# A cross-attention and mixture-of-experts kernel: three turning banks instead of two and a small one, `xn` directly behind the max, and batch work of ScalarE and VectorE moved between steps

## The chip, the cores and the metric

One core of one Trainium2 chip. The metric is the device time of the kernel in microseconds (us); less is better. TensorE, VectorE (DVE), ScalarE (ACT), GpSimd (POOL) and SyncE (SP) each run their own queue of instructions in order and wait for one another by semaphores.

## The reference

Per batch of 16: 512 queries and 1,601 context rows of width 256, all in fp32. Layer norm, one head of attention with a mask, layer norm with gamma and beta, a residual; then layer norm again and a mixture of 8 experts: each token goes to the expert of its highest gate, at the next free one of its 1,024 places (slots by a cumulative sum), through relu(x w1 + b1) w2 + b2, and is scaled by its gate.

```python
def _L0_xattn_ref(queries, keys, values, mask, Wq, bq, Wk, bk, Wv, bv, ln_gamma, ln_beta):
    Q = queries @ Wq + bq
    K = keys @ Wk + bk
    V = values @ Wv + bv
    scores = jnp.einsum('bik,bjk->bij', Q, K) / SCALE
    scores = jnp.where(mask == 0, -jnp.inf, scores)
    probs = jax.nn.softmax(scores, axis=-1)
    context = jnp.einsum('bij,bjk->bik', probs, V)
    ...
    return normed * ln_gamma + ln_beta
...
x = x + _L0_xattn_ref(_layernorm(x, axis=-1), ctx_1024, ctx_1024, mask_BxSxS2_ik1, ...)
x = x + _L0_ffn_ref(_layernorm(x, axis=-1), ...)
```

## The kernel before, in words

**Tiles and steps.** A query tile is 128 rows; a batch has `QT` = 4 tiles, so there are `NT` = 64. The attention phase is a software pipeline written out by hand: `step(at)` exists once per engine and is run for t = -4 to 68. `at.batch` is t // 4 and `at.quarter`, in the code `r`, is t % 4. In step t an engine works on the scores of tile t, the probabilities of tile t - 1, the value product and layer norm of tile t - 2, and the residual row, second layer norm `xn` (tile `xn2`) and router logits of tile t - 3. The work of a whole batch ahead (b + 1) is spread over r: token statistics and normalisation at r = 0 (`token_stats`, `token_moments`, `token_shift`, `tokens_norm`), the turning of the normalised tokens and `ctxT_high(0)`/`ctxT_low(0)` at r = 1, the product with the merged weight (`qk_product`, `qk_high`, `qk_low`) and `ctxT_high(1)`/`ctxT_low(1)` at r = 2, bias sums (`kb_sum`, L617 to L620) at r = 3.

**Precision by two parts.** Every fp32 product is three fp32r matmuls, `three` (L926): high by high, high by low, low by high. So what TensorE writes into a bank is read twice: ScalarE copies it as the high part (`evac`, L513, with `turn_evac`), then VectorE subtracts that to get the low part (`low`, L649, with `turn_low`). The context's low parts are made by GpSimd (`low_part`, L439 to L449), those of its transposed copy by VectorE (`ctxT_low`, L697). GpSimd also multiplies the normalised tokens by `kbias` at r = 2 (L479).

**PSUM.** Eight banks: four hold the scores, one (`outp`) the attention output, two (`turn0`, `turn1`) rotate through the groups of `turn_groups` (L123), and one (`small`) serves the value product, `places` and `logits` in the order of `small_groups` (L141). A group waits in `turn_bank` (L901) until the group two places before it in the list `TURNS` has been read; in `small` each waits for the one before it (`small_free`, L917). In a step the order of `TURNS` is `attn`, four chunks of `probs`, then `xn` twice (r = 1) or `qk` twice (r = 2), then `xn2`.

**TensorE's order in a step** (L1030): scores in four chunks, with the turning of `attn` (L1022) behind the first and the turning of a chunk of `probs` (L973) behind each; then `attend` over the 13 context blocks in pieces, with token turnings, the value product (L1047), `qk_product`, `places`, the turning of `xn2` (L1077) and the logits (L1085) between them.

**ScalarE's order** (L570): high part of `attn`, high parts of the four chunks with the two mask pieces (`mask_prep`) behind the second and third, then batch work, the exponential (L599), high parts of `qk`, the copy of `xn2`, `tokens_norm` at r = 0, `ctxT_high(0)` at r = 1, bias sums at r = 3, the scaling of `attn` (L624), the copy of the logits.

**VectorE's order** (L703): reciprocal, low part of `attn`, low parts of the chunks with the row (`row`, L726) behind the first and token statistics between, then the max with scale and mask (L767), `negmax` (L777), at r = 0 the token moments, `value` (L783), at r = 1 the low parts of the tokens, `xn2` (L793), statistics of `value` and `shiftx` (L694), `scaled` (L805), `ctxT_low` and `qk_low`, and `places` at r = 3.

**GpSimd's order** (L451): power for `xn2`'s deviation (L456), power for the tokens at r = 0 (L460), residual plus beta (L468), power for `value` (L472), the product with `kbias` at r = 2, indirect DMAs of finished rows, and `low_part`.

Of the kernel before, what the change touches and what calls it, by code (L numbers as in the profile page):

```python
# [28 lines left out]
P = 128  # L29
# [9 lines left out]
CH = 512  # L39
# [83 lines left out]
def turn_groups(t):  # L123
# [17 lines left out]
def small_groups(t):  # L141

    out = []
    if tile_ok(t - 2):
        out.append(("value", t - 2))
    if batch_ok(t // QT - 1) and t % QT == QT - 1:
        out.append(("places", t // QT - 1))
    if tile_ok(t - 3):
        out.append(("logits", t - 3))
    return out  # L150


SETUP_TURNS = [("setup", 0, 0), ("setup", 0, 1), ("product", 0, 0)]
SPLIT_KINDS = ("product", "probs", "attn", "xn", "qk")
TURNS = SETUP_TURNS + [g for t in range(FIRST_STEP, LAST_STEP + 1) for g in turn_groups(t)]
TURN_NO = {g: n for n, g in enumerate(TURNS)}
SPLITS = {g: n for n, g in enumerate(g for g in TURNS if g[0] in SPLIT_KINDS)}
SETUP_SMALL = [("setup", 0)]
READ_BY_ACT = ("logits",)
SMALLS = SETUP_SMALL + [g for t in range(FIRST_STEP, LAST_STEP + 1) for g in small_groups(t)]  # L160
SMALL_NO = {g: n for n, g in enumerate(SMALLS)}
SMALL_READ = {g: n for n, g in enumerate(g for g in SMALLS if g[0] not in READ_BY_ACT)}

# [22 lines left out]
def attention(nc, dram, keep):  # L186

    with ExitStack() as ctx:
# [98 lines left out]
        turn = [ctx.enter_context(nc.psum_tensor(f"turn{n}", [P, CH], F32)) for n in range(2)]  # L287
        outp = ctx.enter_context(nc.psum_tensor("outp", [P, CH], F32))
        small = ctx.enter_context(nc.psum_tensor("small", [P, CH], F32))
# [3 lines left out]
        for name in ("consts wqk_in weights_in wv_hi_set wv_lo_set bcast_in blank_set blanks_out "  # L293
                     "turn_full turn_evac turn_low small_full small_read logits_read setup_done "
# [32 lines left out]
        def _(sp):  # L327
# [28 lines left out]
            def step(at):  # L356
# [8 lines left out]
                if tile_ok(t + 1):  # L365
                    if t == -1:
                        sp.wait_ge(S["small_full"], 1)
# [50 lines left out]
        def _(pool):  # L418
# [32 lines left out]
            def step(at):  # L451
# [21 lines left out]
                if batch_ok(b + 1) and r == 2:  # L473

                    pool.wait_ge(S["turn_full"], at.count(nth(TURN_NO, ("xn", b + 1, 1), t, QT)))
                    if t == FIRST_STEP + 2:
                        pool.wait_ge(S["small_read"], 1)
# [32 lines left out]
        def _(act):  # L510
# [7 lines left out]
            def ctxT_high(at, par, k):  # L518

                act.wait_ge(ctxT_in[k], at.count(lambda t: 16 * (t // QT + 2)))  # L520
                a.activation(ctxT_hi[par][:, k, :], ctxT_raw[par][:, k, :], ACT.Copy) \
                    .then_inc(S["ctxT_hi_done"], 1)
# [12 lines left out]
            def qk_high(at, m):  # L535
                g = ("qk", at.batch + 1, m)
                evac(at, g, at.t, QT, qkT_hi[(at.batch + 1) % 2][:, m, :], turn[TURN_NO[g] % 2][:],
# [905 lines left out]
```

## Time and profile before

| | |
|---|---|
| median of 3 runs | 1,329.32 us (1,329.22 to 1,332.1) |
| the profiled execution | 1,326.39 us, its span 1,324.6 us |
| TensorE busy | 1,245.1 us (94%) |
| VectorE busy | 982.6 us (74%) |
| ScalarE busy | 755.8 us (57%) |
| GpSimd busy | 564.8 us (43%) |
| granted TensorE clock | 0.983 of full speed in the mean |

Busy shares are of the span; times in rows are microseconds from its start. A row of the order of time gives start, duration, engine, line, operation and tiles, then how many instructions are merged in it, and in brackets the idle time ahead of it with the instruction that ended it. An engine can take up its next instruction about 0.1 us before the row of the last one ends, so distances of starts are a little shorter than durations. PE is TensorE. The tile `room` holds the tokens of a batch here, `xn` is `xn2`, `ctxT_lo_raw` is the place of `ctxT_lo` before it is overwritten.

### The profile page before, as it was taken

The numbers are of one execution on the slowest core, as the hardware profiler recorded it, in microseconds if no ns is written. First come the engines' busy times: TensorE is split into PE (matmuls) and PEld (weight loads), VectorE is DVE, ScalarE is ACT, GpSimd is POOL, SyncE is SP. The second block draws the span as 40 slices with busy tenths as digits, with TensorE's granted clock in tenths as the row PEclk, the third lists the DMA queues.
The fourth block names the chain that finished last, engine by engine and source line by source line (L and its number), as shares of the span: only waits on it lengthen the run. The fifth ranks groups of instructions, "written<-read, shape, count | busy, mean of one in ns | idle before, by whom it ended". The sixth has DMA issues, their size and how long they took to land.

```text
span 1324.6 us, 23693 instructions
## 1 busy us (share of the span) xinstructions
PE 1245.1 (94%) x8625; PEld 1156.1 (87%) x8625; DVE 982.6 (74%) x2360; ACT 755.8 (57%) x1415; POOL 564.8 (43%) x548
## 2 busy tenths in 40 slices
PE   5999999999999999999999999995699999999997
PEld 4899899899998989989899898994599999999996
DVE  4677787877878778787787877865577777677774
ACT  5676766767667676676766767653143333334331
POOL 3333344443454434544345443433253364255342
PEclk9999999999999999999999999997799999999999
DMA  7776634536345353443534435340312331232200
GB/s 247 247 241 198 208 132 155 178 119 203 134 158 174 123 200 129 165 169 128 197 124 170 161 132 178 105 143 20 144 66 72 115 107 54 90 114 78 74 29 13
DMA packets 96964, 181.93 MB, mean 137 GB/s; under 512 B 8880, under 2 KB 76822, under 8 KB 96720
## 3 DMA queue, kind: packets, MB, share of 16 engines
q1 hardware_dynamic: 90704, 166.31, 37.2%
q0 software_dynamic: 6144, 14.09, 2.8%
q8 instruction: 70, 1.15, 0.4%
q14 instruction: 46, 0.38, 0.1%
HBM read 149.38 MB, written 33.82 MB: 138 GB/s over the span
## 4 chain that ended last, share of the span: by engine, by line
PE 59%; DVE 26%; ACT 8%; issue 4%; POOL 2%; DMA 1%; SPq 0%; POOLq 0%; DVEq 0%; ACTq 0%
DVE probs L767 6%; PE turn L981 5%; PE hps L1340 4%; PE hps L1341 4%; PE acc L1340 4%; PE hps L1342 4%; PE acc L1341 4%; PE acc L1342 4%; PE scores L927 4%; PE scores L929 4%; PE scores L928 4%; ACT probsT_hi L516 3%; DVE over L857 3%; PE outp L929 3%; PE outp L927 3%
## 5 line engine op out<-in xcount | busy, mean ns | idle before, releaser
L927 PE MATMUL outp<-ctx_hi,probsT_hi 128*128 128x256 f32 (+1 forms) x832 | 245.1, 295 | 0.0
L929 PE MATMUL outp<-ctx_hi,probsT_lo 128*128 128x256 f32 (+1 forms) x832 | 233.6, 281 | 0.0
L928 PE MATMUL outp<-ctx_lo,probsT_hi 128*128 128x256 f32 (+1 forms) x832 | 233.1, 280 | 0.0
L1254 ACT ACTIVATE hid_hi<-hid 128x512 fp32r<-128x512 f32 x128 | 81.0, 633 | 237.9 <-DVE hid L1302 237.9
L927 PE MATMUL scores<-ctxT_hi,qkT_hi 128*128 128x402 f32 x512 | 199.4, 389 | 4.6 <-DVE qkT_lo L655 2.5
L653 DVE TENSOR_TENSOR probsT_lo<-turn,probsT_hi 128x512 fp32r<-128x512 f32 (+1 forms) x256 | 149.9, 586 | 57.7 <-ACT probsT_hi L516 55.5
L928 PE MATMUL scores<-ctxT_lo,qkT_hi 128*128 128x402 f32 x512 | 178.1, 348 | 0.0
L929 PE MATMUL scores<-ctxT_hi,qkT_lo 128*128 128x402 f32 x512 | 178.0, 348 | 0.0
L516 ACT ACTIVATE probsT_hi<-turn 128x512 fp32r<-128x512 f32 (+1 forms) x256 | 131.3, 513 | 75.1 <-PE turn L981 66.1
L456 POOL TENSOR_TENSOR row<-ve,halves 128x1 f32<-128x1 f32 x64 | 35.9, 561 | 292.3 <-DVE ve L753 292.2
L1302 DVE TENSOR_SCALAR hid<-hps,room 128x512 f32<-128x512 f32 x128 | 95.7, 748 | 87.1 <-PE hps L1342 86.8
L927 PEld LDWEIGHTS outp<-ctx_hi,probsT_hi 128*128 128x128 f32 (+1 forms) x832 | 156.8, 188 | 2.9
L928 PEld LDWEIGHTS outp<-ctx_lo,probsT_hi 128*128 128x128 f32 (+1 forms) x832 | 157.0, 189 | 0.7
L929 PEld LDWEIGHTS outp<-ctx_hi,probsT_lo 128*128 128x128 f32 (+1 forms) x832 | 156.4, 188 | 0.0
L599 ACT ACTIVATE probs<-probs,negmax 128x1608 f32<-128x1608 f32 x64 | 105.0, 1640 | 84.0 <-DVE negmax L777 84.0
L1340 PE MATMUL acc<-ctx_hi,hid_hi 128*128 128x256 f32 x512 | 147.0, 287 | 1.1 <-DVE hid_lo L1307 1.1
L1341 PE MATMUL acc<-ctx_lo,hid_hi 128*128 128x256 f32 x512 | 144.2, 282 | 0.0
L1342 PE MATMUL acc<-ctx_hi,hid_lo 128*128 128x256 f32 x512 | 143.6, 281 | 0.0
L981 PE MATMUL turn<-ident,probs 128*128 128x128 f32 (+1 forms) x832 | 134.3, 275 | 6.0 <-DVE attnT_lo L653 3.7
L547 ACT ACTIVATE mask_neg<-mask_in,masked 128x804 bf16<-128x804 uint32 (+1 forms) x128 | 122.3, 957 | 0.0
L767 DVE CUSTOM_DVE_ANT_0 probs<-scores,mask_neg 128x1608 f32<-128x1608 f32 x64 | 116.7, 1823 | 3.0 <-PE scores L929 3.0
L444 POOL TENSOR_TENSOR ctx_lo<-ctx_lo_raw,ctx_hi 128x768 fp32r<-128x768 f32 (+2 forms) x48 | 116.1, 2419 | 3.1 <-ACT ctx_hi L530 2.5
(160 smaller groups left out, 3235.3 us busy)
## 6 DMA issues: line engine op xcount, KB each, us to landing
mask_in<-in_mask_BxSxS_ik SPq DMA_DIRECT2D x64, 800.5 KB, 4.5
ctxT_lo_raw<-in_ctx_1024T SPq DMA_DIRECT2D x32, 804.0 KB, 7.4
room<-in_L_ffn_w SPq DMA_DIRECT2D x16, 1024.0 KB, 5.6
ctx_lo_raw<-in_ctx SPq DMA_DIRECT2D x16, 640.0 KB, 7.5
slots<-blank SPq DMA_DIRECT2D x8, 1040.0 KB, 9.4
rows<-slots SPq DMA_DIRECT2D x16, 520.0 KB, 3.4
room<-in_x SPq DMA_DIRECT2D x16, 512.0 KB, 9.2
ctx_lo_raw<-in_ctx SPq DMA_DIRECT2D x16, 512.0 KB
```

The lines of the kernel that those rows point to most:

```text
L444: last = g.tensor_tensor(out=ctx_lo[par][:, j0:full, :], in0=ctx_raw[par][:, j0:full, :], in1=ctx_hi[par][:, j0:full, :].bitcast(F32), op= ...
L516: a.activation(out, in_, kw.pop("func", ACT.Copy), **kw).then_inc(S["turn_evac"], 1)
L547: made = a.activation(mask_neg[:, k0:k1], mask_in[:, k0:k1].bitcast(U32), ACT.Relu, bias=masked[:], scale=-MASKED)
L653: ins = TT(out=out, in0=psum, in1=hi.bitcast(F32), op=ALU.subtract)
L767: v.tensor_tensor_reduce(out=probs[:].rearrange("p (c w) -> p c w", c=NC), in0=scores[:, :, 0:CW], in1=mask_neg[:].rearrange("p (c w) -> p ...
L927: mm(out, w_hi, m_hi, start=first, stop=False)
L928: mm(out, w_hi, m_lo, start=False, stop=False)
L929: return mm(out, w_lo, m_hi, start=False, stop=last)
L981: last = nc.tensor.transpose(bank[0:n, o:o + P], probs[:, j * P:j * P + n], ident[:])
L1340: mm(out, w_hi, m_hi, start=first, stop=False)
L1341: mm(out, w_hi, m_lo, start=False, stop=False)
L1342: return mm(out, w_lo, m_hi, start=False, stop=last)
```

## The change

- `small` is gone; there are three turning banks, and `biases` (setup), `value`, `places` and `logits` become groups of the one rotation. A group waits for the group three places before it. ScalarE's reads count in `EVACS`, VectorE's in `SPLITS`.
- On TensorE the value product stands directly behind the last chunk, both token turnings behind it, and the first four blocks of `attend` are one piece.
- On VectorE `xn2` is computed directly behind `negmax`, then `value`, then the token moments; `ctxT_low(0)` moves from r = 1 to r = 2, ahead of `qk_low(0)`, and `ctxT_low(1)` stands between the two `qk_low`.
- On ScalarE the tokens are normalised in halves: two tiles at the end of r = 0, one each behind the first two chunks of r = 1. Bias sums likewise: two at the end of r = 3, two in r = 0. `ctxT_high(0)` is done by halves of its columns, the first at the end of r = 1, the second ahead of `ctxT_high(1)` in r = 2.

```diff
@@ turn_groups
+    if tile_ok(t - 2):
+        out.append(("value", t - 2, 0))
     if batch_ok(b):
         if r == 1:
             out += [("xn", b, 0), ("xn", b, 1)]
         if r == 2:
             out += [("qk", b, 0), ("qk", b, 1)]
+    if batch_ok(b - 2) and r == 3:
+        out.append(("places", b - 2, 0))
     if tile_ok(t - 3):
-        out.append(("xn2", t - 3, 0))
+        out += [("xn2", t - 3, 0), ("logits", t - 3, 0)]
...
+BANKS = 3
+SETUP_TURNS = [("setup", 0, 0), ("setup", 0, 1), ("product", 0, 0), ("biases", 0, 0)]
+READ_BY_DVE = ("product", "biases", "probs", "attn", "xn", "qk", "value", "places")
+NOT_BY_ACT = ("biases", "value", "places")
...
+SPLITS = {g: n for n, g in enumerate(g for g in TURNS if g[0] in READ_BY_DVE)}
+EVACS = {g: n for n, g in enumerate(g for g in TURNS if g[0] not in NOT_BY_ACT)}
@@ ScalarE
-            def ctxT_high(at, par, k):
+            def ctxT_high(at, par, k, k0=0, k1=SKP):
...
-            def tokens_norm(at):
-
-                act.wait_ge(S["shift_set"], at.count(lambda t: t // QT + 2))
-                for i in range(QT):
-                    xi = xb[(at.batch + 1) % 2][:, i, :]
+            def norm_tokens(at, tiles):
+
+                of = at.batch + 1
+                act.wait_ge(S["shift_set"], of + 1)
+                for i in tiles:
+                    xi = xb[of % 2][:, i, :]
                     last = a.activation(xi, xi, ACT.Identity, bias=shiftx[:, i:i + 1], scale=rstdx[:, i:i + 1])
-                last.then_inc(S["xnorm_done"], 1)
+                if i == QT - 1:
+                    last.then_inc(S["xnorm_done"], 1)
+
+            def kb_sums(of, tiles):
+
+                act.wait_ge(S["kb_prod_set"], of + 1)
+                for i in tiles:
+                    xi = xb[of % 2][:, i, :]
+                    a.activation(xi, xi, ACT.Copy, accum_out=kb_sum[:, i:i + 1]).then_inc(S["kb_sum_set"], 1)
...
                     if tile_ok(t) and c in (1, 2):
                         mask_prep(at, c - 1)
+                    if batch_ok(b + 1) and r == 1 and b >= 0 and c in (0, 1):
+                        norm_tokens(at, (2 + c,))
+                    if batch_ok(b) and r == 0 and c in (0, 1):
+                        kb_sums(b, (2 + c,))
...
                 if batch_ok(b + 1) and r == 2:
+                    ctxT_high(at, (b + 1) % 2, 0, SKP // 2, SKP)
                     ctxT_high(at, (b + 1) % 2, 1)
...
                 if batch_ok(b + 1) and r == 0 and t > FIRST_STEP:
-                    tokens_norm(at)
+                    norm_tokens(at, (0, 1))
                 if batch_ok(b + 1) and r == 1:
-                    ctxT_high(at, (b + 1) % 2, 0)
+                    ctxT_high(at, (b + 1) % 2, 0, 0, SKP // 2)
                 if batch_ok(b + 1) and r == 3:
-                    act.wait_ge(S["kb_prod_set"], at.count(lambda t: t // QT + 2))
-                    for i in range(QT):
-                        xi = xb[(b + 1) % 2][:, i, :]
-                        a.activation(xi, xi, ACT.Copy, accum_out=kb_sum[:, i:i + 1]).then_inc(S["kb_sum_set"], 1)
+                    kb_sums(b + 1, (0, 1))
@@ VectorE
-                if stats:
-                    token_moments(at)
-                if tile_ok(t - 2):
-                    dve.wait_ge(S["small_full"], at.count(nth(SMALL_NO, ("value", t - 2), t)))
-                    TT(out=value[:], in0=small[:, D:2 * D], in1=bv_all[:], op=ALU.add).then_inc(S["small_read"], 1)
-                if batch_ok(b + 1) and r == 1:
-                    for k in range(KT):
-                        g = ("xn", b + 1, k)
-                        low(at, g, t, QT, xnT_lo[:, k, :], turn[TURN_NO[g] % 2][:], xnT_hi[:, k, :])
                 if tile_ok(t - 3):
                     k, i = (t - 3) // QT % 2, (t - 3) % QT
...
                     TS(xn2[:], row[k][:, i, 0:D], mv2[:, 0:1], row[k][:, i, D + 1:D + 2], ALU.subtract, ALU.mult) \
                         .then_inc(S["xn2_done"], 1)
                 if tile_ok(t - 2):
+                    g = ("value", t - 2, 0)
+                    dve.wait_ge(S["turn_full"], at.count(nth(TURN_NO, g, t)))
+                    TT(out=value[:], in0=turn[TURN_NO[g] % BANKS][:, 0:D], in1=bv_all[:], op=ALU.add) \
+                        .then_inc(S["turn_low"], 1)
+                if stats:
+                    token_moments(at)
+                if batch_ok(b + 1) and r == 1:
+                    for k in range(KT):
+                        g = ("xn", b + 1, k)
+                        low(at, g, t, QT, xnT_lo[:, k, :], turn[TURN_NO[g] % BANKS][:], xnT_hi[:, k, :])
...
-                if batch_ok(b + 1) and r == 1:
+                if batch_ok(b + 1) and r == 2:
                     ctxT_low(at, (b + 1) % 2, 0)
-                if batch_ok(b + 1) and r == 2:
+                    qk_low(at, 0)
                     ctxT_low(at, (b + 1) % 2, 1)
-                    qk_low(at, 0)
                     qk_low(at, 1)
@@ TensorE
+                if tile_ok(t - 2):
+                    value_product(at)
                 if batch_ok(b + 1) and r == 1:
                     xn_turn(at, 0)
-                if tile_ok(t - 1):
-                    attend(at, 0, 2)
-                if batch_ok(b + 1) and r == 1:
                     xn_turn(at, 1)
                 if tile_ok(t - 1):
-                    attend(at, 2, 4)
-                if tile_ok(t - 2):
...
+                    attend(at, 0, 4)
```

`value_product` holds the six matmuls that stood there before, into `turn_bank(at, ("value", t - 2, 0), t, 1)`. `places` and `logits` take their banks by `turn_bank` too, and in the setup the merged weight is made in the third bank and the bias products in the first.

## Rows read from the trace of the kernel before

**Rows 1.** Waits of TensorE: who waited for whom, us in total, times, longest

```profile
PE turn L1081 <- DVE xn L793: 13.4, 16, 2.0
PE turn L1027 <- ACT attn L624: 8.8, 16, 0.6
PE turn L1008 <- DVE probsT_lo L653: 4.8, 15, 0.7
...
PE turn L1081 <- DVE qkT_lo L655: 2.2, 14, 0.2
```

**Rows 2.** Order of time, TensorE, steps 0 to 3 of an inner batch

```profile
406.66 0.44 PE L1027 MATMUL turn<-ident,attn 128*128 128x128 f32 x2
...
408.86 0.66 PE L981 MATMUL turn<-ident,probs 128*128 128x128 f32 x4 [0.23 <-DVE attnT_lo L653]
...
420.84 0.44 PE L1027 MATMUL turn<-ident,attn 128*128 128x128 f32 x2 [0.59 <-ACT attn L624]
...
426.30 0.63 PE L1008 MATMUL turn<-ident,room 128*128 128x128 f32 x4 [0.31 <-DVE probsT_lo L653]
...
433.24 0.43 PE L927 MATMUL scores<-ctxT_hi,qkT_hi 128*128 128x402 f32 x1
...
449.66 0.38 PE L1027 MATMUL turn<-ident,attn 128*128 128x128 f32 x2
```

**Rows 3.** Order of time, ScalarE, the same batch

```profile
404.55 0.40 ACT L620 ACTIVATE room<-room 128x256 f32<-128x256 f32 x1
...
409.56 0.60 ACT L516 ACTIVATE probsT_hi<-turn 128x512 fp32r<-128x512 f32 x1 [1.39 <-PE turn L981]
410.05 0.95 ACT L547 ACTIVATE mask_neg<-mask_in,masked 128x804 bf16<-128x804 uint32 x1
411.10 0.60 ACT L516 ACTIVATE probsT_hi<-turn 128x512 fp32r<-128x512 f32 x1
...
418.35 2.08 ACT L557 ACTIVATE room<-room,shiftx,rstdx 128x256 f32<-128x256 f32 x4 [0.29 <-DVE shiftx L694]
...
423.29 0.60 ACT L516 ACTIVATE probsT_hi<-turn 128x512 fp32r<-128x512 f32 x1 [0.94 <-PE turn L981]
...
442.48 1.64 ACT L599 ACTIVATE probs<-probs,negmax 128x1608 f32<-128x1608 f32 x1 [1.04 <-DVE negmax L777]
```

**Rows 4.** Order of time, VectorE, behind the max of step 0

```profile
416.41 0.42 DVE L783 TENSOR_TENSOR value<-small,bv_all 128x256 f32<-128x256 f32 x1
416.74 0.40 DVE L793 TENSOR_SCALAR xn<-row,mv 128x256 f32<-128x256 f32 x1
...
417.63 0.69 DVE L694 SCALAR_TENSOR_TENSOR shiftx<-mvx,rstdx 128x4 f32<-128x4 f32 x1
```

**Rows 5.** Order of time, GpSimd and VectorE in step 1, and VectorE in step 3

```profile
421.90 2.43 POOL L444 TENSOR_TENSOR ctx_lo<-ctx_lo_raw,ctx_hi 128x1024 fp32r<-128x1024 f32 x1
...
422.99 1.63 DVE L726 SCALAR_TENSOR_TENSOR row<-scaled,rstd,xres 128x256 f32<-128x256 f32 x1
...
451.84 0.48 DVE L726 SCALAR_TENSOR_TENSOR row<-scaled,rstd,xres 128x256 f32<-128x256 f32 x1
```

**Rows 6.** Order of time, GpSimd and VectorE: the setup, step 1 of batch 0, step 2

```profile
16.47 2.36 POOL L479 TENSOR_TENSOR room<-room,kbias 128x1024 f32<-128x1024 f32 x1 [0.72 <-PE turn L1008]
...
47.06 0.74 POOL L468 TENSOR_TENSOR xres<-xres,beta_all 128x256 f32<-128x256 f32 x1 [9.77 <-DMA xres<-in_x]
...
47.16 2.33 DVE L700 TENSOR_TENSOR ctxT_lo<-ctxT_lo_raw,ctxT_hi 128x1608 fp32r<-128x1608 f32 x1 [2.04 <-ACT ctxT_hi L521]
...
444.15 1.83 DVE L700 TENSOR_TENSOR ctxT_lo<-ctxT_lo_raw,ctxT_hi 128x1608 fp32r<-128x1608 f32 x1
...
444.61 3.63 POOL L479 TENSOR_TENSOR room<-room,kbias 128x1024 f32<-128x1024 f32 x1
...
445.89 0.74 DVE L655 SCALAR_TENSOR_TENSOR qkT_lo<-turn,qbias,qkT_hi 128x512 fp32r<-128x512 f32 x1
...
447.38 0.75 DVE L655 SCALAR_TENSOR_TENSOR qkT_lo<-turn,qbias,qkT_hi 128x512 fp32r<-128x512 f32 x1 [0.74 <-ACT qkT_hi L516]
```

More of the change, by code:

```diff
@@ L649, in low @@
             def low(at, group, t0, per, out, psum, hi, bias=None):
-                dve.wait_ge(S["turn_evac"], at.count(nth(TURN_NO, group, t0, per)))
+                dve.wait_ge(S["turn_evac"], at.count(nth(EVACS, group, t0, per)))
                 if bias is None:
@@ L823, in router @@
                 if part == 0:
-                    dve.wait_ge(S["logits_read"], at.count(lambda t: t - 3))
+                    dve.wait_ge(S["turn_evac"], at.count(nth(EVACS, ("logits", at.t - 4, 0), at.t)))
                     v.tensor_reduce(best[:], logits[:], AX.X, ALU.max).then_inc(S["best_set"], 1)
@@ L1009, in xn_turn, with value_product @@
                 last.then_inc(S["turn_full"], 1)
+            def value_product(at):
+                t = at.t
+                if t == 2:
+                    pe.wait_ge(S["weights_in"], 32)
+                    pe.wait_ge(S["wv_lo_set"], 1)
+                pe.wait_ge(S["turn_low"], at.count(nth(SPLITS, ("attn", t - 2, 0), t)))
+                bank = turn_bank(at, ("value", t - 2, 0), t, 1)
+                for k in range(KT):
+                    last = three(bank[:, 0:D], attnT_hi[:, k, :], attnT_lo[:, k, :],
+                                 wv_hi[:, k, :], wv_lo[:, k, :], k == 0, k == KT - 1)
+                last.then_inc(S["turn_full"], 1)
             def qk_product(at, m):
@@ L1038, in step @@
                         probs_turn(at, c)
+                if tile_ok(t - 2):
+                    value_product(at)
                 if batch_ok(b + 1) and r == 1:
                     xn_turn(at, 0)
-                if tile_ok(t - 1):
-                    attend(at, 0, 2)
-                if batch_ok(b + 1) and r == 1:
                     xn_turn(at, 1)
                 if tile_ok(t - 1):
-                    attend(at, 2, 4)
-                if tile_ok(t - 2):
-                    if t == 2:
-                        pe.wait_ge(S["weights_in"], 32)
-                        pe.wait_ge(S["wv_lo_set"], 1)
-                    pe.wait_ge(S["turn_low"], at.count(nth(SPLITS, ("attn", t - 2, 0), t)))
-                    small_free(at, ("value", t - 2), t)
-                    for k in range(KT):
-                        last = three(small[:, D:2 * D], attnT_hi[:, k, :], attnT_lo[:, k, :],
-                                     wv_hi[:, k, :], wv_lo[:, k, :], k == 0, k == KT - 1)
-                    last.then_inc(S["small_full"], 1)
+                    attend(at, 0, 4)
                 if batch_ok(b + 1) and r == 2:
@@ L1085, in step @@
                 if tile_ok(t - 3):
-                    pe.wait_ge(S["turn_evac"], at.count(nth(TURN_NO, ("xn2", t - 3, 0), t)))
-                    small_free(at, ("logits", t - 3), t)
+                    pe.wait_ge(S["turn_evac"], at.count(nth(EVACS, ("xn2", t - 3, 0), t)))
+                    bank = turn_bank(at, ("logits", t - 3, 0), t, 1)
                     for k in range(KT):
-                        last = mm(small[:, 0:EXPERTS], xn2T[:, k, :], wg[:, k, :], start=(k == 0), stop=(k == KT - 1))
-                    last.then_inc(S["small_full"], 1)
+                        last = mm(bank[:, 0:EXPERTS], xn2T[:, k, :], wg[:, k, :], start=(k == 0), stop=(k == KT - 1))
+                    last.then_inc(S["turn_full"], 1)
             ATTENTION.run(pe, step)
```

113 lines of the change are left out of this document (45 added, 68 removed).

## The prediction

> **What bounds the kernel now.** The page comes first: TensorE's line of tenths is full over the attention phase, which ends near 900 us, and over the expert phase behind it, which isn't touched. So time can only come from TensorE's idle gaps or go into new ones. The list of waits names the gaps [rows 1]: 13.4 us before the turning of `xn` (16 times), 8.8 us before the turning of `attn` (16), 4.8 us before that of the next batch's tokens (15), 2.2 us where the turning of `xn` lacks a bank (14). With 0.23 us per batch before the second chunk of probabilities [rows 2] that is some 33 us, 2 us in each of 16 batches. A batch is four steps; I call them 0 to 3 by quarter. Then I read one inner batch in order of time, engine by engine. The working below is in the clock of that batch; 14 inner batches (1 to 14) repeat it, the first and the last are taken apart. In step 1 the turning of `attn` starts at 420.84, step 2 starts at 433.24, and in step 3 that turning starts at 449.66 [rows 2]. What moves these three moments moves the end.
>
> **First term, from the max of step 0 to 420.84.** Today TensorE turns the second chunk at 408.86, behind VectorE's low part of `attn`, which holds the bank; ScalarE copies it at 409.56 and the third at 411.10 [rows 2, 3]. With three banks that wait goes. In step 1 the second chunk is copied 2.45 behind the turning of `attn` (423.29 less 420.84); in step 0 that turning is at 406.66, and some 0.15 earlier with two bias sums (0.40 each) fewer ahead of `attn`'s scaling. So the second copy comes at 408.97. Behind it stand 0.5 for itself, the mask piece (0.95, 0.85 to the next issue) and one of the moved bias sums (0.40): the third copy comes at 410.72, 0.38 earlier, and VectorE's low parts and its max with it. Behind the max, `xn` (0.32 to the next issue) and `value` (0.33) now run before the token moments, so variance, GpSimd's power and `shiftx` come 0.65 later against the max [rows 4]. Then ScalarE normalises two tiles instead of four before it scales `attn`: four take 2.08, 1.98 to the next issue, two 0.99 [rows 3]. Sum: -0.38 + 0.65 - 0.99 = **-0.73**. In between, TensorE's waits for `xn` and the second chunk vanish, but it then stands longer at the turning of `attn`; they count only so far as this chain shortens. Bounds: -0.3 (the max isn't earlier) to -1.2 (it comes as early as TensorE could).
>
> **Second term, from there to 433.24.** The value product now stands directly behind the last chunk and takes the bank of the second, hence needs VectorE's low part of it. Ahead of that on VectorE is the addition of the row (L726). It takes 1.63 here and 0.48 in step 3, as GpSimd's subtraction of 2.43, issued 1.1 before it, is still running [rows 5]. Today nobody needs that low part so soon: TensorE's next turning starts 5.46 behind the turning of `attn`, after a wait of 0.31 for the third chunk [rows 2]. Measured from `shiftx`'s end (418.32), GpSimd's subtraction is issued 3.58 later; the row is issued 4.67 later today and 4.67 - 0.99 = 3.68 after the change. So GpSimd stays first, by 0.1, and the row is held almost for the whole 2.43. With `attn` turned at 420.11 and GpSimd at 422.15 (2.04 behind it), the row ends at 4.7 and the low part at 5.4, where TensorE wants it at 4.9. Value product 0.72 (six matmuls); meanwhile the next low part: 5.4 + 0.33 + 0.69, so the first token turning comes at 6.45. Today 6.94 remain from that turning on; after it 6.45 + 6.94 - 0.72 - 0.09 (a change of operand fewer) = 12.58 against 12.40: **+0.18**. The two normalisations moved into this step (0.5 each) delay its third and fourth copies by 0.3, behind the same hold. Bounds: -0.37 (row not held) to +0.5.
>
> **Third term, from there to 449.66.** It makes the sum. `ctxT_low(0)` moves from the end of step 1, where VectorE idled, into step 2, ahead of `qk_low(0)`; `ctxT_low(1)` comes between the two `qk_low`. The second `qk_low` frees the bank that the turning of `attn` in step 3 writes, with two banks as with three. Today it ends at 448.13, 1.5 before that turning [rows 2, 6]. By plain addition: `ctxT` from 444.15 to 445.89, `qk` to 446.56, `ctxT` to 448.30, `qk` to 449.05, still in time, as TensorE comes at 449.4 at the earliest (the bank wait before `xn` goes too). But GpSimd stands in between. Its product with `kbias` was issued at 444.61 and took 3.63; the same instruction took 2.36 in the setup, so it stood 1.27 and began when VectorE's subtraction of `ctxT` ended. The reverse also occurs: a `ctxT` subtraction issued 0.1 behind a GpSimd addition of 0.74 took 2.33 instead of 1.83. `qk_low`, with one input in PSUM, runs beside GpSimd at its usual 0.74 [rows 6]. So after the change `ctxT_low(0)` ends at 445.89, GpSimd holds until 448.24, `qk_low(0)` ends at 446.56, `ctxT_low(1)` is issued and stands until 448.24, ends at 449.93, `qk_low(1)` ends at 450.68, and TensorE turns `attn` at 450.74: **+1.08**. Bounds: -0.25 (no hold) to +1.3.
>
> The Trainium skill, SBUF — State Buffer, section "SBUF: two separate sides", has the rule: VectorE operations with two SBUF inputs and GpSimd share a pair of ports as an exclusive lock, which the first to start keeps for its whole instruction. It speaks against this change, and the trace agrees in both directions (3.63 for 2.36, 2.33 for 1.83). By a split of bandwidth instead, `ctxT_low(1)` would start at once, and this term would be the lower bound.
>
> **Edits costed at nothing.** Half of `ctxT_high(0)` (0.75 on ScalarE) moves ahead of the exponential of step 2, which waits 1.04 for the max there [rows 3]; above that the step would pay. One of the two other bias sums runs behind ScalarE's first copy in step 0, where it idles 1.39 [rows 3]. SP's queue waits for all four bias sums before it loads tokens, but stands until the mask pieces are done anyway, behind which the last sum isn't. `places` and `logits` take a bank each whose former content is read long before. DMAs stay as they are.
>
> **Sum.** An inner batch: -0.73 + 0.18 + 1.08 = +0.53; 14 of them +7.4. The first batch starts late on ScalarE and VectorE alike, and I find no gain in its steps 0 and 1; it pays the third term, +1.1. The last has no next batch and gains the bank wait, -0.4. In the setup `qk_low(0)` stands between the `ctxT` subtractions: 0 to +0.7, I take +0.2. In the tail `xn`, which waits for GpSimd, now stands ahead of `value`: -0.4 to +0.4, I take +0.3. Total +8.6. The profiled execution took 1,326.39, so its like would be 1,335.0; against the median of the runs, 1,329.32, it is 1,337.9.
>
> **Rivals.** (a) The row is issued before GpSimd's subtraction after all. Second term -0.37, a batch -0.02, total +1.2: 1,330.5. For it the margin of 0.1; against it, both follow `shiftx` by durations that hardly vary. 0.17. (b) `ctxT_low(1)` isn't held. Third term -0.25, a batch -0.80, total -11.4: 1,318. Against it stand 15 products of 3.6 us; for it, that this direction shows for `ctxT` only once. 0.15. (c) All gaps go and none comes: 1,329 - 33 = 1,296. Against it: the chain over moments and two normalisations is still longer than TensorE's work. 0.03. (d) The bias sum between mask pieces delays the third copy as much as the bank did, and the max isn't earlier. A batch +0.91, total +14.4: 1,344. It decides where that copy comes at 411.1 or later. 0.09. That three banks bring nothing is in (d).
>
> **The numbers.** The forecast has 0.56. A measurement of this kernel tells about 0.3%, 4 us, from no change. Faster is (b), (c) and a little of (a): 0.20. Within 0.3% is the rest of (a) and the low edge of the forecast: 0.21. Slower: 0.59. The forecast's own range is 1,333 to 1,342; for 8 in 10 it reaches down to (b) and up to (d): 1,316 to 1,345.
>
> **What would show it.** Right: one of two `ctxT` subtractions per batch at 3.4 us instead of 1.83; an idle of about 1.3 us before the turning of `attn` in step 3, put down to `qkT_lo`; no wait for `attnT_lo` before the chunks; waits before the turning of `xn` under 4 us in all; a value product that waits some 0.5 us in step 1; batches 0.5 longer. Wrong: no idle in step 3, or a turning of `attn` in step 1 that comes over 1.2 or under 0.4 us earlier within its batch.

## The result and the profile after

The changed kernel takes 1,337.76 us (median of 7 runs, 1,335.77 to 1,343.91) against 1,329.22 of the kernel before beside it: ratio 1.0082 [1.0058, 1.0106], slower by 8.5 us. The forecast was 1,337.9. The profiled execution took 1,342.75, 5 us above its own median; I come back to that.

The list of waits of TensorE (who waited for whom, us in total, times, longest) answers to [rows 1]:

```profile
PE turn L1033 <- DVE qkT_lo L655: 19.1, 14, 1.4
PE turn L920 <- DVE probsT_lo L653: 5.9, 14, 1.0
PE turn L1033 <- ACT attn L625: 4.7, 9, 0.6
PE turn L1076 <- DVE xn L784: 4.5, 3, 2.4
PE turn L1033 <- ACT logits L505: 4.5, 7, 0.9
```

The waits for `xn` fell from 13.4 us to 4.5, of which 4.1 stand in the last steps, behind the last scores, and those for a bank ahead of the chunks and ahead of `xn` are gone. In their place stand 19.1 us before the turning of `attn` in step 3, in 14 batches, and 5.9 us before the value product. The rows `attn` and `logits` are one wait, that of step 1: ScalarE scales `attn` and copies the logits directly behind it. The same inner batch in order of time, TensorE, answers to [rows 2]:

```profile
411.88 0.43 PE L920 MATMUL scores<-ctxT_hi,qkT_hi 128*128 128x402 f32 x1
...
426.58 0.44 PE L1033 MATMUL turn<-ident,attn 128*128 128x128 f32 x2 [0.59 <-ACT logits L505]
...
432.08 0.36 PE L920 MATMUL turn<-wv_hi,attnT_hi 128*128 128x256 f32 x1 [0.33 <-DVE probsT_lo L653]
...
439.10 0.43 PE L920 MATMUL scores<-ctxT_hi,qkT_hi 128*128 128x402 f32 x1
...
456.70 0.41 PE L1033 MATMUL turn<-ident,attn 128*128 128x128 f32 x2 [1.35 <-DVE qkT_lo L655]
...
467.73 0.43 PE L920 MATMUL scores<-ctxT_hi,qkT_hi 128*128 128x402 f32 x1
```

The first and the last row are the starts of two batches. The same points stand in the batch of [rows 2], whose step 0 starts at 405.31:

| stretch | before | after | difference | forecast |
|---|---|---|---|---|
| start to turning of `attn`, step 1 | 15.53 | 14.70 | -0.83 | -0.73 |
| from there to start of step 2 | 12.40 | 12.52 | +0.12 | +0.18 |
| from there to turning of `attn`, step 3 | 16.42 | 17.60 | +1.18 | +1.08 |
| median of the inner batches | 55.37 | 55.87 | +0.50 | +0.53 |

From the turning of `attn` in step 3 to the next batch it is 11.03 in both.

VectorE and GpSimd in that batch, in order of time, answer to [rows 4 to 6]:

```profile
411.38 2.96 POOL L433 TENSOR_TENSOR ctx_lo<-ctx_lo_raw,ctx_hi 128x1280 fp32r<-128x1280 f32 x1
...
411.45 2.91 DVE L859 TENSOR_SCALAR over<-place 128x4 f32<-128x4 f32 x1
...
419.94 1.82 DVE L767 CUSTOM_DVE_ANT_0 probs<-scores,mask_neg 128x1608 f32<-128x1608 f32 x1
...
424.37 0.68 DVE L694 SCALAR_TENSOR_TENSOR shiftx<-mvx,rstdx 128x4 f32<-128x4 f32 x1 [0.80 <-POOL rstdx L449]
...
428.64 2.40 POOL L433 TENSOR_TENSOR ctx_lo<-ctx_lo_raw,ctx_hi 128x1024 fp32r<-128x1024 f32 x1
428.73 2.60 DVE L726 SCALAR_TENSOR_TENSOR row<-scaled,rstd,xres 128x256 f32<-128x256 f32 x1
...
450.13 1.83 DVE L700 TENSOR_TENSOR ctxT_lo<-ctxT_lo_raw,ctxT_hi 128x1608 fp32r<-128x1608 f32 x1
450.59 3.61 POOL L468 TENSOR_TENSOR room<-room,kbias 128x1024 f32<-128x1024 f32 x1
451.87 0.75 DVE L655 SCALAR_TENSOR_TENSOR qkT_lo<-turn,qbias,qkT_hi 128x512 fp32r<-128x512 f32 x1
452.53 3.36 DVE L700 TENSOR_TENSOR ctxT_lo<-ctxT_lo_raw,ctxT_hi 128x1608 fp32r<-128x1608 f32 x1
454.37 2.46 POOL L482 DMA_INDIRECT slots<-row,slot  x1 [0.17 <-issue]
455.81 0.74 DVE L655 SCALAR_TENSOR_TENSOR qkT_lo<-turn,qbias,qkT_hi 128x512 fp32r<-128x512 f32 x1
```

Read the rows from 450.13 on as two relays. VectorE's first subtraction runs to 451.96, and the product (L468), issued behind it, stands until then and runs to 454.20. The second subtraction, issued at 452.53, shows 3.36 us and ends 1.7 behind the product's end, near its usual 1.83: it stood until GpSimd had ended. The second `qk_low` ends at 456.55, and TensorE turns `attn` at 456.70, after 1.35 us of idle time. The Trainium skill, SBUF — State Buffer, section "SBUF: two separate sides", states the exclusive lock that the prediction weighed; this row agrees with it, with 3.36 against 1.83. At 428.64 and 428.73 stands the margin of 0.1 us of the second term: the row (L726) is issued 0.09 behind GpSimd's subtraction and takes 2.60 where it takes 0.48 by itself. The value product waits for the low part behind it, in 14 batches.

### The profile page after: what moved, and what is told of

Read it like the earlier page. It is cut to its first block, busy times and chain, and to the rows that moved or that the text cites. A ratio compares the mean times of both kernels' runs of the same rounds, so it can differ in the third digit from the quotient of the medians.

```text
span 1340.9 us, 23709 instructions
## 1 busy us (share of the span) xinstructions
PE 1251.1 (93%) x8625; PEld 1167.2 (87%) x8625; DVE 1022.9 (76%) x2360; ACT 753.2 (56%) x1431; POOL 585.3 (44%) x548
## 4 chain that ended last, share of the span: by engine, by line
PE 63%; DVE 23%; ACT 7%; issue 4%; POOL 2%; DMA 1%; SPq 0%; POOLq 0%; DVEq 0%; ACTq 0%
DVE ctxT_lo L700 6%; PE turn L974 5%; PE hps L1335 4%; PE hps L1336 4%; PE scores L920 4%; PE hps L1337 4%; PE acc L1335 4%; PE acc L1336 4%; PE acc L1337 4%; PE outp L922 4%; PE outp L921 4%; PE outp L920 4%; PE scores L921 4%; PE scores L922 4%; DVE probs L767 4%
## 5 line engine op out<-in xcount | busy, mean ns | idle before, releaser
L920 PE MATMUL outp<-ctx_hi,probsT_hi 128*128 128x256 f32 (+1 forms) x832 | 239.2, 288 | 0.0
L433 POOL TENSOR_TENSOR ctx_lo<-ctx_lo_raw,ctx_hi 128x768 fp32r<-128x768 f32 (+2 forms) x48 | 120.0, 2500 | 3.0 <-ACT ctx_hi L520 2.5
```

Of the source, the lines that this page charges most:

```text
L433: last = g.tensor_tensor(out=ctx_lo[par][:, j0:full, :], in0=ctx_raw[par][:, j0:full, :], in1=ctx_hi[par][:, j0:full, :].bitcast(F32), op= ...
L920: mm(out, w_hi, m_hi, start=first, stop=False)
```

## The experiments

A batch is the median distance between the starts of step 1 in neighbouring inner batches, in the profile. The ratio is to runs of the kernel before that were taken beside each, whose medians lie between 1,328.1 and 1,331.2. e11 ran once, so its time has no interval; its argument rests on its rows.

| run | median, us | ratio | batch, us |
|---|---|---|---|
| before | 1,329.22 | 1 | 55.37 |
| after | 1,337.76 | 1.0082 [1.0058, 1.0106] | 55.87 |
| e1_move_alone | 1,348.89 | 1.0144 [1.0119, 1.0169] | 56.41 |
| e2_qk_first | 1,319.09 | 0.9914 [0.9888, 0.9941] | 54.34 |
| e3_no_product | 1,366.23 | 1.0278 [1.0251, 1.0304] | 58.05 |
| e4_row_late | 1,331.07 | 1.0022 [1.0002, 1.0042] | 55.40 |
| e5_norm_whole | 1,352.28 | 1.0192 [1.0166, 1.0218] | 55.9 to 56.4, or 57.5 to 59.3 |
| e6_moments_first | 1,328.79 | 1.0013 [0.9997, 1.0029] | 55.33 |
| e7_ctxT_adjacent | 1,388.72 | 1.0466 [1.0442, 1.0491] | most 59.1 or 60.4 |
| e8_three_edits | 1,304.28 | 0.9824 [0.9806, 0.9842] | 53.33 |
| e9_ports_free | 1,336.76 | 1.0040 [1.0025, 1.0055] | 55.80 |
| e10_sum_last | 1,305.58 | 0.9810 [0.9793, 0.9827] | 53.35 |
| e11_late_low_part | 1,312.18, one run | beside 1,327.99 | 54.33 |

**The third term alone: e1_move_alone.** The kernel before, with only VectorE's order of the four batch steps changed:

```diff
-                if batch_ok(b + 1) and r == 1:
-                    ctxT_low(at, (b + 1) % 2, 0)
                 if batch_ok(b + 1) and r == 2:
-                    ctxT_low(at, (b + 1) % 2, 1)
+                    ctxT_low(at, (b + 1) % 2, 0)
                     qk_low(at, 0)
+                    ctxT_low(at, (b + 1) % 2, 1)
                     qk_low(at, 1)
```

> The kernel before with one part of the change alone: ctxT_low(0) moved from step 1 to step 2, ahead of qk_low(0), and ctxT_low(1) between the two qk_low. Nothing is left out of the computation. Theory H (the second ctxT_low is held by GpSimd's product with kbias, and so the bank that the turning of attn in step 3 needs comes late): one of two L700 per batch at 3.4 us, an idle of about 1.1 us before the turning of attn in step 3, a batch of 56.5 instead of 55.4 us, total 15 x 1.1 = +16 us, about 1,345. Rival B (three banks and the new order on TensorE make the loss, not the move): a batch within 0.2 of 55.4, total within 3 us of 1,329.

Measured: the batch 1.04 longer than before, the kernel 1.4% slower. In order of time, GpSimd, VectorE and TensorE:

```profile
456.52 3.61 POOL L479 TENSOR_TENSOR room<-room,kbias 128x1024 f32<-128x1024 f32 x1
...
458.47 3.36 DVE L700 TENSOR_TENSOR ctxT_lo<-ctxT_lo_raw,ctxT_hi 128x1608 fp32r<-128x1608 f32 x1
...
462.63 0.41 PE L1026 MATMUL turn<-ident,attn 128*128 128x128 f32 x2 [0.92 <-DVE qkT_lo L655]
```

The same 3.36, and the same wait, here of 0.92. With two banks too, the moved subtraction alone brings the loss; the rest of the change gains. Inner batches make 14.6 of the 19.9 us; in the profile the first scores come 4.0 later as well, and the first batch is 1.6 longer.

**Its remedy: e2_qk_first.** The changed kernel, with the second `qk_low` ahead of the second `ctxT_low`:

```diff
                     qk_low(at, 0)
-                    ctxT_low(at, (b + 1) % 2, 1)
                     qk_low(at, 1)
+                    ctxT_low(at, (b + 1) % 2, 1)
```

> The changed kernel with qk_low(1) ahead of ctxT_low(1). Nothing is left out. Theory H: qk_low(1) ends about 1.5 us before TensorE wants its bank, ctxT_low(1) ends before VectorE is wanted for the low part of attn; the idle before the turning of attn in step 3 goes (1.35 to 0), the batch from 55.9 to 54.5, total 14 x -1.35 less 1.3 = about -20 us, 1,318. Rival W (VectorE has too much to do in steps 2 and 3, in whatever order): the wait moves to the low part of attn or of the first chunk, the batch stays above 55.5.

```profile
446.62 0.75 DVE L655 SCALAR_TENSOR_TENSOR qkT_lo<-turn,qbias,qkT_hi 128x512 fp32r<-128x512 f32 x1 [0.60 <-ACT qkT_hi L505]
447.29 2.01 DVE L700 TENSOR_TENSOR ctxT_lo<-ctxT_lo_raw,ctxT_hi 128x1608 fp32r<-128x1608 f32 x1
...
448.57 0.38 PE L1033 MATMUL turn<-ident,attn 128*128 128x128 f32 x2
```

Kernel and batch come as expected. The bank is free from 447.37 on, 1.2 before TensorE wants it; the subtraction comes when GpSimd is nearly done (2.01), and the row of TensorE has no idle time. The batch is 1.53 shorter than that of the changed kernel, and 1.03 shorter than that of the kernel before.

**The lock without its holder: e3_no_product.** The changed kernel with GpSimd's product cut to one element; it leaves out the rest of the product:

```diff
-                    g.tensor_tensor(out=xk, in0=xk, in1=kbias[:].unsqueeze(1).broadcast_to([P, QT, D]),
+                    g.tensor_tensor(out=xk[:, 0, 0:1], in0=xk[:, 0, 0:1], in1=kbias[:, 0:1],
                                     op=ALU.mult).then_inc(S["kb_prod_set"], 1)
```

> The changed kernel with GpSimd's product with kbias cut to one element per row, so that the bias added to the scores' maximum is wrong; all else, the order too, is as in the changed kernel. Theory H: both L700 of a batch at 1.83 us, no idle before the turning of attn in step 3, the batch from 55.9 to 54.5, total about 1,318. Rival W (the length of VectorE's own work, not GpSimd, makes the bank late): qk_low(1) ends as late as in the changed kernel, L700 about 1.8 us longer only in part, the batch stays at 55.9.

A miss: the batch is not shorter, it is 2.2 longer than in the changed kernel.

```profile
459.11 1.04 POOL L482 DMA_INDIRECT slots<-row,slot  x1 [0.16 <-issue]
459.47 4.25 DVE L700 TENSOR_TENSOR ctxT_lo<-ctxT_lo_raw,ctxT_hi 128x1608 fp32r<-128x1608 f32 x1
460.18 1.85 POOL L433 TENSOR_TENSOR ctx_lo<-ctx_lo_raw,ctx_hi 128x768 fp32r<-128x768 f32 x1
...
464.53 0.66 PE L1033 MATMUL turn<-ident,attn 128*128 128x128 f32 x2 [2.28 <-DVE qkT_lo L655]
```

Without the product, GpSimd went on earlier to its next work, an indirect DMA and its own subtraction (L433). The row at 460.18 shows no stretching: GpSimd ran from 460.18 to 462.03, though VectorE's subtraction was issued 0.71 before it, and this one ended at 463.72, 1.69 behind GpSimd's end. So the rows say that the holder was exchanged, not removed; and of the two, the one with the later row went first. Behind the idle of 2.28 TensorE ran at half clock for a while, and from the turning of `attn` to the next batch 12.34 passed instead of 11.03.

**Which GpSimd instruction held it: e9_ports_free.** e3 with that subtraction of GpSimd (L433) moved from step 2 to step 3, ahead of its other half:

```diff
-                if batch_ok(b + 1) and r >= 2:
-                    low_part((b + 1) % 2, r - 2, at.count(lambda t: len(PARTS) * (t // QT + 1) + r - 1))
+                if batch_ok(b + 1) and r == 3:
+                    for h in range(2):
+                        low_part((b + 1) % 2, h, at.count(lambda t: len(PARTS) * (t // QT + 1) + h + 1))
```

> As e3 (GpSimd's product with kbias cut to one element per row, so that the bias in the scores' maximum is wrong), and GpSimd's first part of the context's low parts moved from step 2 to step 3, ahead of its second part. In e3 the product's successors on GpSimd, an indirect DMA and that low part, were issued earlier in its place, and the second ctxT_low took 4.25 us. Theory H+ (any reading instruction of GpSimd holds VectorE's subtraction, and it is passed over as long as GpSimd's queue has the next one ready): with nothing left but the indirect DMA the second L700 takes 1.83 to 2.5 us, the idle before the turning of attn in step 3 is 0 to 0.5 us instead of 2.2. Rival W (the length of VectorE's own queue): it stays at 1 us or more. Steps 3 and 0 get longer by up to 1.5 us for another reason, as GpSimd's two low parts now follow each other there, so only the second L700 and the way from step 2 to that turning count (17.6 us in the changed kernel, 18.5 in e3).

```profile
449.10 1.04 POOL L482 DMA_INDIRECT slots<-row,slot  x1 [0.17 <-issue]
449.46 1.82 DVE L701 TENSOR_TENSOR ctxT_lo<-ctxT_lo_raw,ctxT_hi 128x1608 fp32r<-128x1608 f32 x1
...
452.09 0.41 PE L1034 MATMUL turn<-ident,attn 128*128 128x128 f32 x2
```

With no GpSimd subtraction near it, VectorE's takes 1.82, beside an indirect DMA that overlaps it by 0.7: the DMA doesn't hold it. The stretch from step 2 to the turning of `attn` in step 3 is 16.06 (17.60 after, 18.5 in e3). The batch is all the same 55.80, as both halves of GpSimd's subtraction now stand at the end of step 3: step 0 waits 10.0 us in all for `attnT_lo` and is 1.5 longer.

**Who goes first: e11_late_low_part.** e3 with a wait of GpSimd ahead of the same subtraction, at its old place:

```diff
                 if batch_ok(b + 1) and r >= 2:
+                    if r == 2 and tile_ok(t - 3):
+                        pool.wait_ge(S["turn_evac"], at.count(nth(EVACS, ("xn2", t - 3, 0), t)))
                     low_part((b + 1) % 2, r - 2, at.count(lambda t: len(PARTS) * (t // QT + 1) + r - 1))
```

> As e3 (the product cut to one element per row, so that the bias in the scores' maximum is wrong), with one wait more: in step 2 GpSimd's low part of the context waits for ScalarE's copy of xn2, so that it is issued some 0.3 us later, at about 1.0 us into the second ctxT_low instead of 0.7, and stood at a wait instead of ready behind the indirect DMA. In e3 that low part ran at once (1.85 us) though VectorE's subtraction had been issued 0.7 us before it, and VectorE took 4.25; in e9, without the low part, VectorE took 1.82. If GpSimd's ready instruction had taken the ports ahead of its issue (first come, first served, but by the queue), VectorE now comes first: the second L700 at 1.83 and the low part at about 2.6 us. If a GpSimd instruction takes the ports from a VectorE instruction that runs, the second L700 is again above 4 us (1.0 + 1.85 + 1.7).

```profile
494.59 1.04 POOL L482 DMA_INDIRECT slots<-row,slot  x1 [0.17 <-issue]
494.95 1.82 DVE L702 TENSOR_TENSOR ctxT_lo<-ctxT_lo_raw,ctxT_hi 128x1608 fp32r<-128x1608 f32 x1
496.00 2.48 POOL L433 TENSOR_TENSOR ctx_lo<-ctx_lo_raw,ctx_hi 128x768 fp32r<-128x768 f32 x1 [0.37 <-ACT xn2T L507]
```

Now the subtraction of GpSimd comes 1.05 behind VectorE's row instead of 0.71, and it is GpSimd that stands: 2.48 for 1.85, ending 1.71 behind VectorE's end. Step 3 has no idle time, and the batch is 54.33, 3.7 shorter than in e3, which differs by this wait alone; 1.3 of the 3.7 is e3's stretch at half clock.

**Both subtractions together: e7_ctxT_adjacent.** The changed kernel with both `ctxT_low` ahead of both `qk_low`:

```diff
                     ctxT_low(at, (b + 1) % 2, 0)
-                    qk_low(at, 0)
                     ctxT_low(at, (b + 1) % 2, 1)
+                    qk_low(at, 0)
                     qk_low(at, 1)
```

> The changed kernel with both ctxT_low ahead of both qk_low in step 2. Nothing is left out. Asks who gets the ports when VectorE's next instruction wants them too and GpSimd's product stands waiting. If GpSimd gets them: the second L700 is held about 2.4 us, qk_low(1) ends 0.6 us later than in the changed kernel, the batch is 56.5. If VectorE keeps them: both L700 at 1.83 us, GpSimd's product at about 5.4 us, qk_low(1) ends at about 15.8 us into step 2, no idle in step 3, the batch is 54.5.

```profile
470.65 5.77 DVE L700 TENSOR_TENSOR ctxT_lo<-ctxT_lo_raw,ctxT_hi 128x1608 fp32r<-128x1608 f32 x2
471.12 3.61 POOL L468 TENSOR_TENSOR room<-room,kbias 128x1024 f32<-128x1024 f32 x1
...
477.22 0.58 PE L1084 MATMUL turn<-wg,xn2T 128*128 128x8 f32 x4 [2.94 <-DVE qkT_lo L655]
```

Neither of the two batches expected came. On the lock the run is clear: two subtractions by themselves are 3.65, here they are 5.77, and the product between them still ends at 474.73. Between two instructions of VectorE that follow each other directly, GpSimd got its turn. The time came from something I had overlooked: the first `qk_low` is late too, its bank is wanted by the logits (L1084), and TensorE waited 41.3 us there in 14 batches; behind each of these waits it ran at half clock for a while.

**The second term: e4_row_late.** The changed kernel, with the row's addition behind the low part that the value product needs:

```diff
-                    STT(out=x1, in0=scaled[:], scalar=rstd1[:], in1=xres[(t - 3) % 4][:],
-                        op0=ALU.mult, op1=ALU.add).then_inc(S["x1_done"], 1)
                 if tile_ok(t - 1):
                     probs_low(at, 1)
+                if tile_ok(t - 3):
+                    STT(out=x1, in0=scaled[:], scalar=rstd1[:], in1=xres[(t - 3) % 4][:],
+                        op0=ALU.mult, op1=ALU.add).then_inc(S["x1_done"], 1)
```

> The changed kernel with the addition of the row (L726) behind the low part of the second chunk on VectorE instead of ahead of it. Nothing is left out. Theory H2 (in step 1 the row, held by GpSimd's subtraction, delays the bank of the value product): in step 1 the value product no longer waits (0.33 to 0); but the row then delays the third chunk's low part, which frees the bank of the first token turning, wanted 0.7 us later; so the step gets 0.0 to 0.4 us shorter and the batch 55.9 becomes 55.5 to 55.9. Rival (the value product waits for the copy by ScalarE, late behind the normalisations): no change in the wait.

```profile
429.44 0.99 DVE L729 SCALAR_TENSOR_TENSOR row<-scaled,rstd,xres 128x256 f32<-128x256 f32 x1
```

0.99 instead of 2.60, hardly a wait of the value product (0.4 us, once), 12.05 instead of 12.52 from the turning of `attn` to step 2, and the batch 0.47 shorter than that of the changed kernel.

**The normalisation in halves: e5_norm_whole.** All four tiles in step 0 again:

```diff
-                    if batch_ok(b + 1) and r == 1 and b >= 0 and c in (0, 1):
-                        norm_tokens(at, (2 + c,))
...
-                    norm_tokens(at, (0, 1))
+                    norm_tokens(at, range(QT))
```

> The changed kernel with all four normalisations at the end of step 0 again, the other splits kept. Nothing is left out. Theory H1 (the first term: the chain from the max over moments, GpSimd's power, shiftx and the normalisations to attn sets the turning of attn in step 1): that turning comes 1.0 us later, the idle before it goes from 0.6 to 1.6 us, but the row then leaves GpSimd's subtraction sooner and step 1 gets shorter by 0.3; a batch of 56.5 instead of 55.9, total about +9 us, 1,347. Rival (TensorE's own work sets that moment): no change.

```profile
432.96 0.44 PE L1031 MATMUL turn<-ident,attn 128*128 128x128 f32 x2 [1.57 <-ACT logits L505]
```

TensorE waits 1.57 there, 1.0 longer than in the changed kernel; this is the -0.99 of the first term, measured. From there to step 2 some 0.8 come back, so that undisturbed batches are only 0.1 to 0.2 longer. But 7 of the 14 inner batches took 57.5 to 59.3, with TensorE at half clock behind one of their two idle times or both. The kernel became 14.5 us slower than the changed one, where some 9 were expected.

**The order behind the max: e6_moments_first.** Token moments directly behind the maximum again:

```diff
+                if stats:
+                    token_moments(at)
                 if tile_ok(t - 3):
...
-                if stats:
-                    token_moments(at)
```

> The changed kernel with the token moments directly behind negmax in step 0, ahead of xn2 and value. Nothing is left out. Theory H1: shiftx comes 0.65 us earlier, the turning of attn in step 1 as well (14.70 into the batch becomes 14.1), xn2 comes 0.4 later and TensorE waits for it, which costs nothing as it waits at attn anyway; but GpSimd's subtraction comes earlier with it and the row is held as before: a batch of 55.3, total -8 us, 1,330. Rival (xn2 at once behind the max is what the first term gains by): the batch gets longer by 0.4.

The turning of `attn` in step 1 comes at 14.18 within its batch instead of 14.70, and the batch is 0.54 shorter, as expected. The wait before `xn` returns (12.3 us, 16 times); the batch is shorter all the same, as the wait for `attn` behind it is gone.

**The three together: e8_three_edits.** The edits of e2, e4 and e6 on the changed kernel.

> The changed kernel with qk_low(1) ahead of ctxT_low(1), the row behind the second low part, and the moments directly behind negmax. Nothing is left out. By H, H1 and H2 the gains add: -1.35 - 0.6 - 0.2 per batch, a batch of 53.7, total about 1,307; faster than both kernels. If the waits take each other's place, the batch stays above 54.3.

```profile
407.97 1.82 DVE L768 CUSTOM_DVE_ANT_0 probs<-scores,mask_neg 128x1608 f32<-128x1608 f32 x1
...
414.07 0.44 PE L1034 MATMUL turn<-ident,attn 128*128 128x128 f32 x2
```

1,304.28, 1.8% under the kernel before: the batch is 53.33, shorter than the 53.7 expected. Its step 0 starts at 399.90, so `attn` is turned at 14.17, without idle time ahead of it. What is left in the batches is mostly the waits for `xn`, 12.8 us in all.

**Does the bias sum delay the max: e10_sum_last.** e8, with the second of step 0's bias sums behind the last chunk:

```diff
-                    if batch_ok(b) and r == 0 and c in (0, 1):
-                        kb_sums(b, (2 + c,))
+                    if batch_ok(b) and r == 0 and c in (0, 3):
+                        kb_sums(b, (2 + c // 3,))
```

> The version of e8 with the second of the two bias sums of step 0 behind ScalarE's last chunk instead of behind its first mask piece. Nothing is left out. Theory H1 with its bias sum (0.40 us between the mask pieces delays the third chunk, VectorE's low parts and the max): the max comes 0.4 earlier against the step, and with it xn2, for which TensorE waits 0.8 per batch in e8: a batch 0.3 to 0.4 us shorter, total 4 to 6 us under e8, about 1,299. Rival (another wait, as the mask or VectorE's own statistics, sets the max): no difference from e8.

```profile
405.39 0.60 ACT L505 ACTIVATE probsT_hi<-turn 128x512 fp32r<-128x512 f32 x1
...
408.33 1.82 DVE L768 CUSTOM_DVE_ANT_0 probs<-scores,mask_neg 128x1608 f32<-128x1608 f32 x1
```

A miss: step 0 starts at 400.27 here, so ScalarE's third copy did come earlier, at 5.12 instead of 5.34, but the max stands at 8.06, in e8 at 8.07. The batch is the same.

## Why the prediction was right, and where it was not

**Third term** (+1.08, measured +1.18): shown in both directions. e1 makes it alone in the old kernel, e2 takes it out of the new one by an order that changes no work. Rival (b) is out by the 3.36 of both traces. That GpSimd is what holds the subtraction is shown by e9, where it takes 1.82; that it was the product, in the changed kernel, by its end at 454.20 and the subtraction's 1.7 behind it. e3 was to show that directly and couldn't, as another instruction of GpSimd then held the subtraction. The prediction took it that the one issued later stands, which e3 contradicts as far as its rows give the starts. In step 2 VectorE's first subtraction now starts 11.03 in, 10.91 before, which is the 0.1 that the term lacked. The prediction's lower bound for the stretch without a hold was -0.25; e2 and e9 measure -0.34 and -0.36.

**Second term** (+0.18, measured +0.12): the margin of 0.1 was 0.09, the hold full (2.60), and undoing it in e4 gives 0.47. Rival (a) is out.

**First term** (-0.73, measured -0.83): the -0.99 of the two normalisations is shown by e5 (+1.0), the order behind the max (+0.65) by e6, which takes back 0.52 of it. For the max I had -0.38, by ScalarE's third copy; this is the term that was mis-sized. Within step 0 that copy starts at 5.79 before and 5.33 after, and the max at 8.54 and 8.06: -0.48. `shiftx` starts at 12.32 before and 12.49 after, so that the order behind the max made the full +0.65; with -0.48 the three terms give -0.82. VectorE in the kernel before stood twice there, in order of time:

```profile
410.19 0.69 DVE L653 TENSOR_TENSOR probsT_lo<-turn,probsT_hi 128x512 fp32r<-128x512 f32 x1 [0.39 <-ACT probsT_hi L516]
...
411.73 0.69 DVE L653 TENSOR_TENSOR probsT_lo<-turn,probsT_hi 128x512 fp32r<-128x512 f32 x1 [0.19 <-ACT probsT_hi L516]
```

These 0.58 are gone after the change, against 0.14 by which the held 128x4 instruction ends later in its step (2.48 instead of 2.34). In the changed kernel VectorE is busy without a gap from there to the max, so a still earlier copy is worth nothing: e10 makes it 0.2 earlier and the max stays. What starts that chain is the 128x4 instruction (L859), held until GpSimd's subtraction (L433) ends. The prediction took the copy for what sets the max; that holds for the kernel before, and no longer for the one after. Rival (d) needed the copy as late as before and falls with the 5.33. Rival (c) is out by the 19.1 us of new waits.

**Outside the inner batches** the term of the first batch failed. The prediction gave it +1.1 by the third term, and this did not come: from the first scores to step 1 of the next batch it took 62.6 before and 62.9 after, and TensorE has no wait before `attn` in step 3 (there are 14, not 15). The second subtraction of VectorE is held there too, but TensorE turns `attn` before the second `qk_low` has run:

```profile
63.62 3.38 DVE L700 TENSOR_TENSOR ctxT_lo<-ctxT_lo_raw,ctxT_hi 128x1608 fp32r<-128x1608 f32 x1
...
66.00 0.38 PE L1033 MATMUL turn<-ident,attn 128*128 128x128 f32 x2
...
66.92 0.74 DVE L655 SCALAR_TENSOR_TENSOR qkT_lo<-turn,qbias,qkT_hi 128x512 fp32r<-128x512 f32 x1
```

By `turn_groups`, step 2 of the first batch has no `xn2` and no `logits`, so the group three places before `attn` is `value`, and not the second `qk`. The last batch has -0.6 for -0.4, and from there to the expert phase it is +0.4 for +0.3. For the setup the prediction had +0.2; in the two profiles the first scores start at 23.65 and 26.77, but across the runs this moment lies between 24 and 29, with TensorE at half clock in some, so what the change costs there stays open. 14 times 0.50 is 7.0 of the 8.5. That the total of +8.6 was met to 0.1 is therefore in part luck: the first batch's +1.1 did not come, and setup and clock put about as much in its place, in shares that no profile of the median run gives.

The prediction's side sums have small slips that move no conclusion: its first term adds up to -0.72, rival (a) to +0.9 instead of +1.2, rival (d) to +13.9 instead of +14.4. Of its signs one failed in the letter, the waits before `xn` under 4 us: they are 4.5, of which 0.4 lie in batches.

**The clock** was in no term. The profiled execution of the changed kernel is 16.4 above that of the kernel before: some 7 in inner batches by their median, 3.1 in the setup, 2.8 in the expert phase, whose code is the same, and 1.6 and 1.8 more in two of the batches. One of these two, by its turning of `attn` in step 3:

```profile
735.99 0.65 PE L1033 MATMUL turn<-ident,attn 128*128 128x128 f32 x2 [1.35 <-DVE qkT_lo L655]
```

The same moment by windows (stretch and its length, busy time of PE, PEld, VectorE, ScalarE and GpSimd with their instructions, granted clock, DMA share, GB/s):

```profile
736.00:738.00 2.00, 2.00 (x9) 1.99 (x10) 0.42 (x1) 0.85 (x2) 1.95 (x2) 0.50 0.17 60
738.00:740.00 2.00, 2.00 (x11) 1.88 (x10) 1.18 (x3) 0.13 (x1) 0.00 (x0) 0.64 0.00 0
```

Behind the idle of 1.35 TensorE was granted 0.50, 1.2 of its 2.4 GHz, and came back only within the next row (0.64 in the mean); the turning itself takes 0.65 instead of 0.41. In the other 12 batches the same idle had no such sequel.

## What to carry to other kernels

Before an instruction with two SBUF inputs is moved on VectorE, look at what GpSimd has issued, or has ready behind that, around the new place, and put first what frees a PSUM bank: e2 turned a loss of 0.8% into a gain of 0.9% by swapping two lines. A change of several parts is worth splitting: three of its orders cost about 0.5, 0.5 and 1.5 us a batch beside gains that were real, and undoing just those gave 1.8% over the kernel before. Taking a suspect's work away doesn't test it when this lets the next instruction take its place; delay the next one too.

## What the runs showed of the hardware

- **The later row can go first.** In e3 GpSimd's subtraction, with a row 0.71 behind VectorE's, ran at its usual length (1.85) and VectorE's took 4.25; in e11, behind a wait and 1.05 later, GpSimd stood and VectorE's took 1.82. In e3 it stood ready in GpSimd's queue, directly behind an indirect DMA. Whether that DMA reserved the ports for it, or the row shows GpSimd's start too late, these runs don't tell. The lock's rule, that the first to start keeps it (the Trainium skill, SBUF — State Buffer, section "SBUF: two separate sides"), can't be read from the starts in the profile there; where they differ, the measurement decides.
- **An indirect DMA of GpSimd is stretched.** 2.46 in the changed kernel beside VectorE's held subtraction, which ended at 455.89, against 1.04 in e3, e9 and e11; 2.47 in e1 and e2. Where it was stretched it was issued while VectorE's subtraction ran, and ended 0.94 behind it; in e3, e9 and e11 it was issued 0.36 ahead of that subtraction. In return it held nobody (e9).
- **A tiny instruction can be held as long as a large one.** VectorE's 128x4 row at 411.45 took 2.91 and ended 0.02 behind GpSimd's subtraction, issued 0.07 ahead of it; in the last two batches, with no such subtraction beside it, the same line took 0.16.
- **Short idle times and the clock.** Behind 0.92 of idle in step 3 (e1) no batch was slowed; behind 1.35 in the changed kernel 2 of 14, with 1.5 to 1.6 each; with 1.35 and 1.57 in one batch (e5), 7 of 14; behind the 2.2 to 2.3 of e3 every one of 13, with 1.3 and more; behind 2.9 ahead of the logits (e7) all 14. With none there (e2, e9, e11) none was. So a stall in this kernel can cost more than its length: up to 0.98 no idle ahead of `attn` in step 3 had this sequel, from 1.35 on some, from 2.2 on all.
